# An FFN's down product and its eviction, two chunks behind the up product in place of one

## The chip, the cores and the metric

The kernel runs on one core of a Trainium2 chip. The metric is the device time of one execution in microseconds. Engines are named as in the profile: PE is TensorE (PEld its weight loads), ACT is ScalarE, DVE is VectorE, POOL is GpSimd, SP is SyncE, which here only issues DMAs.

## What is computed

The input `x` is 64 images of 55 x 55 tokens with 96 channels. Layer 0 is a depthwise convolution. Layer 1 adds a Fourier mixer and then an FFN to each token. The change touches only the order of work around the FFN:

```python
x = conv(x) * x + bias + x                            # layer 0
t = tokens(x)                                         # 3025 tokens per image
h = relu(bn(ln(t) @ w1.T))                            # 96 -> 192
X = fft(h, axis=tokens); y = ifft(gate(X)).real       # gate: diagonal weights and relu
t = t + bn(y @ w2.T)                                  # 192 -> 96
h = relu(qlinear(ln(t), W1, b1))                      # FFN up, 96 -> 384
t = t + qlinear(h, W2, b2)                            # FFN down, 384 -> 96
# qlinear multiplies in FP8 (5 exponent, 2 mantissa bits) and rounds its sums to FP16
```

## The kernel before

The convolution is a stage of its own and takes about the first 1.2 ms. Then `mixer_stage` works through the 64 images in a software pipeline: in pass `i` every engine does the forward transform of image `i` (`first`), the spectral part of image `i-1` (`second`), the inverse transform over rows and the residual of image `i-2` (`prep`), and the FFN of image `i-3` (`third`). Passes 0 to 3 and 63 to 66 are written out, 4 to 62 are a hardware loop. Passes 3 to 64 have `second`, `prep` and `third` together. Each engine has its own in-order list of instructions, written by hand in its own `part` function, and only semaphores tie them to each other.

A pass has two stages. In the first the forward transform and the gate run, with the FFN's transposes (L1054) at its end. The second is the one that the change touches. An image's 3025 tokens are laid out as 121 partitions x 25 columns, and the columns are cut into `NC` = 7 chunks of 4, 4, 4, 4, 3, 3, 3 (`CHUNK`); the spectrum's 31 pairs into 7 chunks of 5, 5, 5, 4, 4, 4, 4 (`MIXED`). Lines by chunk `c`:

- PE: `mix(c)` (L1034, L1036) multiplies the spectrum by w2 into PSUM bank `c % 2`; `up(c)` (L1078) is the FFN's first product into banks 4 to 6; `inverse(c)` (L1065) writes bank 2; `inverse_rows(c)` (L958) banks 0, 1 and 3 and is done three steps later (`LAG`); `down(c)` (L1094) is the FFN's second product, into bank 7, the only bank for it. Under `third`, `mix(0)` is done earlier, among the transposes.
- ACT evicts: `out_w2(c)` (L757) what mix wrote, `wide(c)` (L771) what up wrote as FP16 into `y16`, `out_inverse(c)` (L763) what inverse wrote, `narrow(c)` (L779) what down wrote into `z16`. `wide` and `narrow` wait for their target buffers as well as for PE.
- DVE: `residual(c)` (L885) adds what inverse_rows wrote to the token tile and waits for `o_ready`, because POOL reads the same tile `t2` for the image before; statistics of it (L800); then, for the FFN, bias and relu on `y16` (L924, three instructions) and the cast to FP8 in `hq` (L930). Between them stand the layer-norm roots of the next image.
- POOL adds the bias to `z16` (L675) and the token tile to that (L678), into `o_sb`, two buffers, freed by the store of two chunks before.
- SP stores `o_sb` (L646), and between chunks 1 and 2, and 4 and 5, the mixed spectrum (L634), which waits for out_inverse.

`down(c)` waits for `z_ready` of chunk c-1 (bank 7 has been evicted) and for `hq_ready` of chunk c:

```python
if c:
    pe.wait_ge(z_ready, b * NC + c)
...
pe.wait_ge(hq_ready, b * NC + c + 1)
```

Of the kernel before, what the change touches and what calls it, by code (L numbers as in the profile page):

```python
# [106 lines left out]
NC = 7  # L107
# [11 lines left out]
LAG = 3  # L119
EARLY = 3  # L120
ROOT_C = 3
TILE_AT = (0, 2, 4, 6, 7, 9, 10, 12)


# [166 lines left out]
def mixer_stage(nc, x1, p, a_d, g_d, out):  # L291
    with ExitStack() as ctx:
# [261 lines left out]
        def ring(b, c, n=NC):  # L554

            return b * n + max(c - 1, 0)
# [129 lines left out]
        def _(act):  # L686
            def root(s, b):
                act.wait_ge(ln_step[s], b * LN_STEPS + 5)
                nc.scalar.activation(rstd[s][:, :], sq[s][:, :], ACT.Sqrt).then_inc(root_ready[s], 1)
# [3 lines left out]
            def part(i, first, second, prep, third, more):  # L693
                def turn_out(c):
                    act.wait_ge(turned, i * NC + c + 1)
                    act.wait_ge(w1_done, i * HALVES + max(2 * (c - 1), 0))
                    n = CHUNK[c + 1] - CHUNK[c]
                    nc.scalar.activation(xnt[c % 2][:, 0:n, :],  # L698
                                         ps[0:C + 1, 4, :].rearrange("p (j t) -> p j t", j=JC)[:, 0:n, 0:U],
                                         ACT.Copy).then_inc(turned_used, 1)  # L700
# [10 lines left out]
                def gate_in(t):  # L711
                    p0, p1, _, hf = group(t)
                    xc = spectra(t)
                    xr, xi = xc[:, :, 0:Q // 2], xc[:, :, Q // 2:Q]
                    sv = spec[0:HH, hf, p0:p1, 0:Q // 2]
                    act.wait_ge(x_done, (i - 1) * TILES + t + 1)
                    act.wait_ge(s_ready, (i - 1) * TILES + max(t - 1, 0))
                    nc.scalar.activation(gate_buffer(gc, t), xr, ACT.Identity, bias=rb[:, hf:hf + 1],
                                         scale=rd[:, hf:hf + 1])
                    act.wait_ge(v_ready, (i - 1) * TILES + max(t - 1, 0))  # L720
                    nc.scalar.activation(gate_buffer(gq, t), xr, ACT.Identity, bias=ibias[:, hf:hf + 1],
                                         scale=idg[:, hf:hf + 1])
                    nc.scalar.activation(sv, xi, ACT.Abs, scale=idg[:, hf:hf + 1])
                    nc.scalar.activation(xr, xr, ACT.Abs, bias=rb[:, hf:hf + 1],
                                         scale=rd[:, hf:hf + 1]).then_inc(c_ready, 1)
# [5 lines left out]
                for h in range(HALVES + 2):  # L731
                    if first and 1 <= h <= HALVES:
                        relu(h - 1)
                    if first and h % 2 == 1 and h // 2 + 1 < NC:
                        turn_out(h // 2 + 1)
                    if second and h - 1 in TILE_AT:
                        gate_in(TILE_AT.index(h - 1))
                    if third and h == 2:
# [15 lines left out]
                def out_w2(c):  # L754
                    act.wait_ge(w2_done, (i - 1) * NC + c + 1)
                    p0, p1 = MIXED[c], MIXED[c + 1]
                    nc.scalar.activation(mixed[:, p0:p1, :].rearrange("p k c -> p (k c)"),  # L757
                                         ps[0:Q, c % 2, 0:(p1 - p0) * C], ACT.Copy).then_inc(w2_ready, 1)

                def out_inverse(c):  # L760
                    act.wait_ge(i_done, (i - 1) * NC + c + 1)
                    p0, p1 = MIXED[c], MIXED[c + 1]
                    nc.scalar.activation(mixed[:, p0:p1, :].rearrange("p k c -> p (k c)"),  # L763
                                         ps[0:Q, 2, 0:(p1 - p0) * C], ACT.Copy).then_inc(g_ready, 1)

                def wide(c):
                    b = i - 3
                    act.wait_ge(f1_done, b * NC + c + 1)
                    act.wait_ge(hq_ready, ring(b, c))
                    n = (CHUNK[c + 1] - CHUNK[c]) * U  # L770
                    nc.scalar.activation(y16[c % 2][:, :, 0:n], ps[:, 4:4 + FM, 0:n],  # L771
                                         ACT.Copy).then_inc(y16_ready, 1)

                def narrow(c):
                    b = i - 3
                    act.wait_ge(f2_done, b * NC + c + 1)
                    act.wait_ge(o_ready, ring(b, c))
                    n = CHUNK[c + 1] - CHUNK[c]
                    nc.scalar.activation(z16[c % 2][:, 0:n, :].rearrange("p j c -> p (j c)"),  # L779
                                         ps[0:U, 7, 0:n * C], ACT.Copy).then_inc(z_ready, 1)  # L780

                for c in range(NC + 1):
                    if second and c < NC:
                        out_w2(c)
                    if third and c < NC:
                        wide(c)
                    if second and c:
                        out_inverse(c - 1)
                    if third and c:
                        narrow(c - 1)  # L790
                    if more and c == ROOT_C - 1:
                        root(0, i + 1)

            run_all(act, part)

        @block.vector
        def _(dve):
# [24 lines left out]
            def inverse_root(s, b):  # L822

                dve.wait_ge(root_ready[s], b + 1)
                then(nc.vector.reciprocal(diff[s][:, :], rstd[s][:, :]), s, b, 6)
                then(nc.vector.tensor_tensor(var[s][:, :], diff[s][:, :], diff[s][:, :], ALU.mult), s, b, 7)
                then(nc.vector.tensor_tensor(var[s][:, :], var[s][:, :], sq[s][:, :], ALU.mult), s, b, 8)
                then(nc.vector.tensor_scalar(var[s][:, :], var[s][:, :], -0.5, 1.5, ALU.mult, ALU.add), s, b, 9)
                then(nc.vector.tensor_tensor(rstd[s][:, :], diff[s][:, :], var[s][:, :], ALU.mult), s, b, 10)
# [10 lines left out]
            def part(i, first, second, prep, third, more):  # L840
# [6 lines left out]
                def rows_out(h):  # L847
                    c = h // 2
                    dve.wait_ge(a_done, i * HALVES + h + 1)
                    if h % 2 == 0:  # L850
                        dve.wait_ge(a_stored[c % AR], slot_uses(i, c, AR) * 16)
                    at = 2 * (h % 2)
                    n = half(h)[1] - half(h)[0]
                    nc.vector.tensor_copy(arow[c % AR][:, at:at + n, :].rearrange("p j h -> p (j h)"),  # L854
                                         ps[0:M, 7, 0:n * H]).then_inc(a_ready, 1)
# [40 lines left out]
                for h in range(HALVES + 3):  # L896
                    if first and 2 <= h < HALVES + 2:
                        rows_out(h - 2)
                    if second and h - 2 in TILE_AT:
                        t = TILE_AT.index(h - 2)  # L900
                        gate(t)
# [12 lines left out]
                for c in range(NC + LAG):  # L914
# [17 lines left out]
                    if more and c < 4 - EARLY:  # L932
# [3 lines left out]
                        if n == 3:  # L936
                            variance(0, i + 1, last)
                    if more and c == ROOT_C:
                        inverse_root(0, i + 1)
# [7 lines left out]
        def _(pe):  # L947
            def part(i, first, second, prep, third, more):
# [65 lines left out]
                for h in range(HALVES + 2):  # L1014
                    if first and h >= 2:
                        rows(h - 2)
                    if second and h in TILE_AT:
                        columns(TILE_AT.index(h))
                    if first and h < HALVES:
# [62 lines left out]
                def down(c):  # L1082
                    b = i - 3
                    if c:
                        pe.wait_ge(z_ready, b * NC + c)
                    elif first:
                        pe.wait_ge(a_ready, (i + 1) * HALVES)
                    else:
                        pe.wait_ge(z_ready, b * NC)
                    pe.wait_ge(hq_ready, b * NC + c + 1)  # L1090
                    pe.sem_inc(pe_passed, 1)
                    for j in range(CHUNK[c + 1] - CHUNK[c]):
                        for m in range(FM):
                            last = nc.tensor.matmul(ps[0:U, 7, C * j:C * (j + 1)],  # L1094
                                                    hq[c % 2][:, m, j * U:(j + 1) * U], w2q[:, m, :],
                                                    start=(m == 0), stop=(m == FM - 1))
                    last.then_inc(f2_done, 1)

                for c in range(NC + LAG):
                    if second and c < NC and not (third and c == 0):  # L1100
                        mix(c)
                    if third and c < NC:
                        up(c)
                    if second and 1 <= c <= NC:
                        inverse(c - 1)
                    if prep and c >= LAG:
                        inverse_rows(c - LAG)
                    if third and 1 <= c <= NC:
                        down(c - 1)

            run_all(pe, part)


# [38 lines left out]
```

## Time and profile before

| | |
|---|---|
| median of 3 runs | 6206.72 us (6203.02 to 6210.03) |
| the profiled execution | 6218.28 us |
| its span, first to last instruction | 6216.1 us |
| mean granted clock of PE | 0.951 of full speed |
| PE busy | 5297.6 us, 85% |
| DVE busy | 4527.8 us, 73% |
| ACT busy | 3248.1 us, 52% |
| POOL busy | 1951.5 us, 31% |

All durations below come from the profiled execution. A busy PE is not PE at its peak, since its matmuls are pipelined and their ends are modelled. In a row of a timeline, what stands in brackets is the time that the engine sat idle before the row's first instruction and what released it; "issue" there means that the profile shows no releaser.

### The profile page before, as it was taken

To read this page: it belongs to the slowest core of one execution; us is meant where nothing else is said; L and a number is where in the kernel's file an instruction comes from. 1 tells how busy PE (TensorE), PEld (TensorE's weight loads), DVE (VectorE), ACT (ScalarE), POOL (GpSimd) and SP (SyncE) were. 2 spreads that over 40 slices of the span, in tenths; PEclk is the share of its full clock that TensorE was granted. 3 is DMA by queue.
4 is the path that set the end of the run, shared out by engine and by line. 5 is a ranking of instruction groups with operands and counts; after the bars stand their busy time and mean duration, and the time that the engine had idled before them with its cause. 6 is when DMAs were issued, how large, how long until landed. Compare 5 with 4: busy or idle time off the path is not lost. (4 is left out here: it accounts for less than half of the span.)

```text
span 6216.1 us, 136648 instructions
## 1 busy us (share of the span) xinstructions
PE 5297.6 (85%) x44298; PEld 4566.4 (73%) x44298; DVE 4527.8 (73%) x12660; ACT 3248.1 (52%) x6469; POOL 1951.5 (31%) x1924
## 2 busy tenths in 40 slices
PE   8999996488888888888888888888888888888887
PEld 8889996377777777777777777777777777777775
DVE  4555664457777777777777777777777777777776
ACT  0000000256666666666666666666666666666664
POOL 0000000123333333434333343334333333333343
PEclk9999998689999999999999999999999999999995
DMA  6665655355555555555555555555555555555552
GB/s 223 180 188 171 193 171 161 85 137 140 139 137 137 141 137 136 141 142 139 139 139 138 140 139 141 142 141 139 140 140 141 139 140 142 139 136 138 139 139 55
DMA packets 681435, 892.28 MB, mean 144 GB/s; under 512 B 240785, under 2 KB 629130, under 8 KB 659530
## 3 DMA queue, kind: packets, MB, share of 16 engines
q1 hardware_dynamic: 610124, 800.99, 50.7%
q10 hardware_dynamic: 71174, 89.35, 4.7%
q8 instruction: 100, 1.64, 0.1%
q14 instruction: 37, 0.30, 0.0%
HBM read 505.60 MB, written 384.61 MB: 143 GB/s over the span
## 5 line engine op out<-in xcount | busy, mean ns | idle before, releaser
L664 POOL TENSOR_TENSOR spec<-spec,gc 96x400 f32<-96x400 f32 (+1 forms) x512 | 488.7, 955 | 2473.3 <-DVE spec L864 2473.3
L1007 PEld LDWEIGHTS ps<-fb,acol 100*96 100x96 f32 x7936 | 778.8, 170 | 316.0 <-DVE gv L868 233.7
L1007 PE MATMUL ps<-fb,acol 100*96 100x100 f32 x7936 | 815.4, 257 | 124.2 <-DVE gv L868 116.2
L675 POOL TENSOR_TENSOR z<-z,b2q 121x384 f16<-121x384 f16 (+1 forms) x448 | 397.4, 887 | 1560.0 <-ACT z L779 1560.0
L989 PE MATMUL ps<-hid,fa 121*128 121x384 f32 (+1 forms) x1792 | 708.6, 477 | 187.5 <-DVE arow L854 106.7
L707 ACT ACTIVATE hid<-ps,rstd 121x192 f32<-121x192 f32 x1600 | 602.7, 432 | 482.8 <-PE ps L978 482.6
L1034 PE MATMUL ps<-w2t,spec 97*100 97x96 f32 x3968 | 718.2, 264 | 19.1 <-DVE spec L875 19.1
L259 DVE SCALAR_TENSOR_TENSOR xout<-cps,xin 114x351 f32<-114x351 f32 (+3 forms) x512 | 402.4, 786 | 443.0 <-PE cps L286 443.0
L1036 PE MATMUL ps<-w2t,spec 96*100 96x96 f32 x3968 | 702.3, 260 | 0.0
L667 POOL TENSOR_SCALAR gv<-gv 96x400 f32<-96x400 f32 (+1 forms) x512 | 663.9, 1297 | 106.4 <-DVE gv L868 106.3
L854 DVE COPY arow<-ps 128x384 f32<-128x384 f32 (+1 forms) x896 | 454.3, 507 | 323.9 <-PE ps L989 293.7
L282 PE MATMUL cps<-xin,toep 114*114 114x117 f32 (+3 forms) x3072 | 615.6, 283 | 85.2 <-DMA xin<-in_x 71.9
L978 PE MATMUL ps<-w1t,xnt 97*121 97x192 f32 x3200 | 680.7, 330 | 0.7 <-ACT xnt L698 0.7
L1094 PEld LDWEIGHTS ps<-w2q,hq 128*121 128x121 fp8e5 x4800 | 326.5, 139 | 420.3 <-issue 394.7
L924 DVE TENSOR_SCALAR y<-y,b1q 128x484 f16<-128x484 f16 (+1 forms) x1344 | 521.7, 444 | 120.2 <-ACT y L771 112.7
L771 ACT ACTIVATE y<-ps 128x1452 f16<-128x1452 f32 (+1 forms) x448 | 561.0, 1252 | 56.2 <-PE ps L1078 43.1
L1094 PE MATMUL ps<-w2q,hq 128*121 128x96 fp8e5 x4800 | 350.0, 222 | 269.3 <-issue 263.7
L1034 PEld LDWEIGHTS ps<-w2t,spec 97*100 97x100 f32 x3968 | 544.3, 176 | 39.6 <-issue 29.3
L286 PE MATMUL cps<-xin,toep 114*114 114x96 f32 (+1 forms) x3072 | 570.4, 268 | 0.0
L488 ACT ACT_TABLE_LOAD x1 | 1.3, 1283 | 1078.8 <-PEq L164 1078.8
L978 PEld LDWEIGHTS ps<-w1t,xnt 97*121 97x121 f32 x3200 | 514.7, 185 | 55.4 <-ACT xnt L698 1.0
L1036 PEld LDWEIGHTS ps<-w2t,spec 96*100 96x100 f32 x3968 | 537.2, 176 | 0.0
(101 smaller groups left out, 11296.9 us busy)
## 6 DMA issues: line engine op xcount, KB each, us to landing
a_d<-arow SPq DMA_DIRECT2D x256, 384.0 KB, 3.6
acol<-a_d SPq DMA_DIRECT2D x64, 1200.0 KB
grow<-g_d SPq DMA_DIRECT2D x128, 600.0 KB, 7.4
tok<-x_d SPq DMA_DIRECT2D x64, 1134.4 KB
t_res<-x_d SPq DMA_DIRECT2D x64, 1134.4 KB
acol<-a_d SPq DMA_DIRECT2D x64, 1125.0 KB
a_d<-arow SPq DMA_DIRECT2D x192, 288.0 KB, 5.1
xin<-in_x SPq DMA_DIRECT2D x256, 211.5 KB, 5.7
```

The costliest lines, as they stand in the source:

```text
L282: nc.tensor.matmul(o[0:GP, :], toep[0:GP, ch, GP:2 * GP], xs[:, pad:pad + cols], start=True, stop=False)
L286: last = nc.tensor.matmul(o[0:GP, 0:cols - step + pad], toep[0:GP, ch, 0:GP], xs[:, step + pad:], start=False, stop=True)
L667: nc.gpsimd.tensor_scalar(gate_buffer(gv, t), gate_buffer(gv, t), 0.0, None, ALU.max).then_inc(v_cut, 1)
L707: last = nc.scalar.activation(hid[h % 2][:, j, :], ps[0:U, 5 + h % 2, j * H:(j + 1) * H], ACT.Relu, scale=rstd[0][:, s0 + j:s0 + j + 1])
L771: nc.scalar.activation(y16[c % 2][:, :, 0:n], ps[:, 4:4 + FM, 0:n], ACT.Copy).then_inc(y16_ready, 1)
L924: last = nc.vector.tensor_scalar(y16[c % 2][:, m, 0:n], y16[c % 2][:, m, 0:n], b1q[:, m:m + 1], 0.0, ALU.add, ALU.max)
L978: last = nc.tensor.matmul(ps[0:U, 5 + h % 2, j * H:(j + 1) * H], xnt[c % 2][:, 2 * (h % 2) + j, :], w1t[:, :], start=True, stop=True)
L989: nc.tensor.matmul(ps[0:M, 7, 0:n * H], fa[:, :], hid[h % 2][:, 0:n, :].rearrange("p j h -> p (j h)"), start=True, stop=True).then_inc(a_d ...
L1007: last = nc.tensor.matmul(ps[0:HH, 2 - 2 * (t % 2) + n // 4, 128 * (n % 4):128 * (n % 4) + Q], acol[:, p0 + n, hf * HH:(hf + 1) * HH], fb[ ...
L1034: nc.tensor.matmul(o, spec[0:HH + 1, 0, p, :], w2t[0:HH + 1, 0, :], start=True, stop=False)
L1036: last = nc.tensor.matmul(o, spec[0:HH, 1, p, :], w2t[0:HH, 1, :], start=False, stop=True)
L1094: last = nc.tensor.matmul(ps[0:U, 7, C * j:C * (j + 1)], hq[c % 2][:, m, j * U:(j + 1) * U], w2q[:, m, :], start=(m == 0), stop=(m == FM - 1))
```

## The change

In ACT's `part` the loop over chunks gets one more step, and `narrow` is called two steps behind `wide` in place of one. In PE's `part` the call of `down` goes from the end of step `c` (chunk c-1) to the beginning of step `c` (chunk c-2). `EARLY_MIX` = 1 stands for the condition `c == 0`. DVE, POOL and SP are as before, and so are all waits and buffers.

```diff
--- before.py
+++ after.py
@@ -119,6 +119,7 @@
 LAG = 3
 EARLY = 3
 ROOT_C = 3
+EARLY_MIX = 1
 TILE_AT = (0, 2, 4, 6, 7, 9, 10, 12)
 
 
@@ -779,15 +780,15 @@
                     nc.scalar.activation(z16[c % 2][:, 0:n, :].rearrange("p j c -> p (j c)"),
                                          ps[0:U, 7, 0:n * C], ACT.Copy).then_inc(z_ready, 1)
 
-                for c in range(NC + 1):
+                for c in range(NC + 2):
                     if second and c < NC:
                         out_w2(c)
                     if third and c < NC:
                         wide(c)
-                    if second and c:
+                    if second and 1 <= c <= NC:
                         out_inverse(c - 1)
-                    if third and c:
-                        narrow(c - 1)
+                    if third and c >= 2:
+                        narrow(c - 2)
                     if more and c == ROOT_C - 1:
                         root(0, i + 1)
 
@@ -1097,7 +1098,9 @@
                     last.then_inc(f2_done, 1)
 
                 for c in range(NC + LAG):
-                    if second and c < NC and not (third and c == 0):
+                    if third and 2 <= c < NC + 2:
+                        down(c - 2)
+                    if second and c < NC and not (third and c < EARLY_MIX):
                         mix(c)
                     if third and c < NC:
                         up(c)
@@ -1105,8 +1108,6 @@
                         inverse(c - 1)
                     if prep and c >= LAG:
                         inverse_rows(c - LAG)
-                    if third and 1 <= c <= NC:
-                        down(c - 1)
 
             run_all(pe, part)
```

## Rows read from the trace of the kernel before

**Rows 1.** The page, busy time, share of the span and instructions of each engine.

```profile
PE 5297.6 (85%) x44298; PEld 4566.4 (73%) x44298; DVE 4527.8 (73%) x12660; ACT 3248.1 (52%) x6469; POOL 1951.5 (31%) x1924
```

**Rows 2.** Waits: engine, line, releaser: us in total, times, longest us.

```profile
ACT z L779 <- PE ps L1094: 421.3, 384, 3.7
PEld ps L1094 <- issue: 394.7, 446, 3.1
...
DVE t L885 <- POOL o_sb L678: 34.8, 62, 0.8
ACT mixed L763 <- PE ps L1065: 34.5, 79, 1.8
```

**Rows 3.** Windows: 60 passes, then single ones: us, busy by engine, PEclk, DMA.

```profile
1374.77:6014.88 4640.11, 3998.27 (x32881) 3342.18 (x32880) 3664.89 (x10861) 3038.69 (x6060) 1826.80 (x1801) 0.98 0.56 139
2621.19:2697.01 75.82, 65.03 (x550) 54.20 (x548) 61.04 (x182) 50.60 (x101) 30.29 (x31) 1.00 0.57 142
3550.65:3628.12 77.47, 66.70 (x550) 55.57 (x548) 61.01 (x182) 50.61 (x101) 30.31 (x31) 0.98 0.55 139
3003.59:3082.14 78.55, 68.08 (x550) 56.97 (x548) 61.03 (x182) 50.71 (x101) 30.40 (x31) 0.96 0.56 137
```

**Rows 4.** Timeline of PE, 3021 to 3043: start us, us, instructions, idle before.

```profile
3021.23 0.84 PE L1094 MATMUL ps<-w2q,hq 128*121 128x96 fp8e5 x12 [1.15 <-issue]
...
3025.52 0.82 PE L1094 MATMUL ps<-w2q,hq 128*121 128x96 fp8e5 x12
...
3029.47 0.82 PE L1094 MATMUL ps<-w2q,hq 128*121 128x96 fp8e5 x12
...
3034.19 0.68 PE L1094 MATMUL ps<-w2q,hq 128*121 128x96 fp8e5 x9 [0.60 <-issue]
...
3037.32 0.83 PE L958 MATMUL ps<-grow,ia 128*121 128x384 f32 x2
3037.99 0.66 PE L1094 MATMUL ps<-w2q,hq 128*121 128x96 fp8e5 x9
...
3042.09 0.68 PE L1094 MATMUL ps<-w2q,hq 128*121 128x96 fp8e5 x9 [2.19 <-issue]
```

**Rows 5.** Timeline of ACT, 3020 to 3030.

```profile
3020.51 0.56 ACT L763 ACTIVATE mixed<-ps 100x480 f32<-100x480 f32 x1
...
3024.18 1.38 ACT L771 ACTIVATE y<-ps 128x1452 f16<-128x1452 f32 x1
3025.45 0.56 ACT L763 ACTIVATE mixed<-ps 100x480 f32<-100x480 f32 x1
3026.39 0.49 ACT L779 ACTIVATE z<-ps 121x384 f16<-121x384 f32 x1 [0.37 <-PE ps L1094]
...
3028.30 1.08 ACT L771 ACTIVATE y<-ps 128x1089 f16<-128x1089 f32 x1
3029.28 0.48 ACT L763 ACTIVATE mixed<-ps 100x384 f32<-100x384 f32 x1
```

**Rows 6.** Timeline of DVE, 3020 to 3042.

```profile
3020.21 0.92 DVE L930 CAST hq<-y 128x1452 fp8e5<-128x1452 f16 x1
...
3039.31 1.63 DVE L924 TENSOR_SCALAR y<-y,b1q 128x363 f16<-128x363 f16 x3
3041.07 0.92 DVE L930 CAST hq<-y 128x1089 fp8e5<-128x1089 f16 x1
```

**Rows 7.** Windows of PE: us, busy (instructions), PEclk, DMA share, GB/s.

```profile
3041.00:3042.00 1.00, 0.00 (x0) 1.00 0.64 135
...
3043.00:3044.00 1.00, 1.00 (x4) 0.50 0.56 182
```

**Rows 8.** Timelines of POOL and of SP's DMA issues, 3030 to 3038.

```profile
3030.90 0.91 POOL L675 TENSOR_TENSOR z<-z,b2q 121x384 f16<-121x384 f16 x1 [1.37 <-ACT z L779]
3031.97 0.94 POOL L678 TENSOR_TENSOR o_sb<-t,z 121x384 f32<-121x384 f32 x1 [0.17 <-POOL z L675]
...
3037.05 0.73 POOL L678 TENSOR_TENSOR o_sb<-t,z 121x288 f32<-121x288 f32 x1 [0.84 <-DMA out<-o_sb]
...
3030.46 7.78 SPq L646 DMA_DIRECT2D out<-o_sb  x3
```

## Prediction

> **What bounds the kernel now.** I read the busy shares first: TensorE (PE) is busy 85% of the span, ScalarE (ACT) 52% [rows 1]. So a change is worth what it does to PE's waits. Then I cut the trace into passes of the mixer loop, from the first transpose of one pass to that of the next. Sixty passes take 4640.11 us, 77.34 us each. One with the clock at full speed throughout takes 75.82, one with a single stretch at half speed 77.47, one with two such stretches 78.55 [rows 3]. A half-speed stretch after the FFN thus costs 77.47 - 75.82 = 1.65 us, a second one 1.08, and the clock costs 77.34 - 75.82 = 1.52 us in the mean pass. Next the list of waits: PE's weight loads for the down product wait 394.7 us in all, and ACT's z eviction waits 421.3 us for the down product [rows 2]. Last, the timeline of the FFN stage of one pass. I call the start of the down product of chunk c D(c). D(1) is at 3021.23 after 1.15 us of idle PE, D(2) at 3025.52 and D(3) at 3029.47 with no idle, D(4) at 3034.19 after 0.60, D(5) at 3037.99 with none, D(6) at 3042.09 after 2.19 [rows 4]. The idle ones follow the FP8 casts of VectorE (DVE): cast(1) ends at 3020.21 + 0.92 = 3021.13, cast(6) at 3041.07 + 0.92 = 3041.99, each 0.1 us before its D [rows 6].
>
> **What the diff changes, engine by engine.** *PE: nothing.* down(c-1) stood last in step c; it now stands first in step c+1. Between these places lies no instruction, in the steps with inverse_rows too. The first mix left out under `third` is mix(0), with EARLY_MIX = 1 as before. So the wait that a later down product should hide (1.15 and 2.19 us) isn't covered by any new work of PE: nothing is gained there. DVE, POOL and SP keep their order too. *ACT: narrow(c) moves* from behind out_inverse(c) to behind out_inverse(c+1), past out_w2(c+2), wide(c+2) and out_inverse(c+1). It issues one instruction and no DMA. Instruction counts stay the same everywhere; all of the effect is in waits.
>
> **The wait that is added.** There is one PSUM bank (7) for z: down(c) waits for narrow(c-1). Before, narrow(c-1) came a whole chunk ahead (narrow(2) starts at 3026.39, D(3) at 3029.47 [rows 4, 5]). Now narrow(c-1) stands behind wide(c+1) and out_inverse(c), and these need up(c+1) and inverse(c), which are the work of PE just ahead of down(c). PE must stand still until ACT has gone through wide, out_inverse and narrow. Behind the waiting down product are queued mix(c+2), up(c+2), inverse(c+1), and for them ACT waits: the loop closes, and its length is the new step.
>
> Its length from rows. ACT's successive instructions overlap by 0.1 us (wide(3) lasts 1.38, the next starts 1.27 later [rows 5]), so out_inverse occupies 0.46 (five pairs) or 0.38 (four). For the handover ACT to PE I take 0.12 us, an estimate from the 0.10 between a cast's end and D(1) [rows 4, 6].
> - D(1): inv(1) starts at 3020.51, narrow(0) would start at 3020.97 and end at 3021.46, so D(1) = 3021.58, 0.35 later than now [rows 4, 5].
> - D(2): wide(3) starts 24.18 - 21.23 = 2.95 after D(1); plus 1.27 to inv(2), 0.46, narrow 0.49, handover 0.12 = 5.29. D(2) = 3026.87, 1.35 later. PE alone would take 25.52 - 21.23 = 4.29: it idles 1.00 us.
> - D(3): wide(4) starts 28.30 - 25.52 = 2.78 after D(2), plus 0.98 + 0.38 + 0.49 + 0.12 = 4.75 against 3.95 now. D(3) = 3031.62, 2.15 later, 0.80 idle.
> - D(4): again 4.75: 3036.37. Now it is 34.19 - 29.47 = 4.72, with DVE's 0.60 wait inside. So 2.18 later.
> - D(5): about 4.5, smaller tiles: 3040.9, 2.9 later, PE idle 0.7.
> - D(6) goes by DVE, not by this loop. Its chain is inverse_rows(3) on PE, residual(3), statistics, relu(6), cast(6). inverse_rows(3) starts 3.13 after D(4) (3037.32 - 3034.19), so at 3039.50, ends at 3040.33, and from its end to D(6) it is 42.09 - 38.15 = 3.94 now [rows 4, 6]. That would give 3044.27. relu(6) lasts 1.63 us now for three tiles, while POOL works beside it. In the new order POOL's adds for chunk 4 end earlier in it, and I take 0.2 off: D(6) = 3044.05, about 2.0 us later. The idle 2.19 ahead of it shrinks to 1.2, since PE reaches it later.
>
> So the stage grows by 2.0 us, bounds 1.5 (each handover 0.15 shorter) and 2.5 (relu and cast meet POOL worse). Of 0.35 + 1.00 + 0.80 + 0.70 + 0.03 (D(4)) added ahead of D(6), 0.9 is given back by DVE's wait being no longer the last.
>
> **What is behind the moved step.** POOL starts its two adds after narrow, so each o tile is ready one chunk later. DVE's residual(c) waits for it: already 34.8 us in all now, in 62 passes [rows 2]. The two adds take 32.91 - 30.90 = 2.0 us [rows 8]. o(1) ends at 3026.75 + 0.1 + 2.0 = 3028.9, and residual(1) follows only cast(3) and a root's steps; narrow(4) ends at 3040.8, o(4) with the smaller tiles at 3042.6, and residual(4) follows cast(6), due to end at 3043.9. So it is covered, by 1.3 us there. If that cover were gone, each microsecond would come back in D(6). SP stores tiles one chunk later, between the same two mixed stores. POOL's o(4) waits 0.84 us now for the store of o(2), issued at 3030.46, 6.6 us before [rows 8]; in the new order that store is issued at about 3033.8 and o(4) wants its buffer at 3041.8, 8 us on, so this wait vanishes. The last narrow is behind D(6) as before, and residual(6) comes about 1.9 late with the rest. Two last passes have no mix; there narrow(c-1) waits only for wide(c+1). I take 4 us for both together, bounds 0 and 11 (14 steps of 0.8).
>
> **The clock.** PE's granted clock is 1.00 while it idles before D(6) (busy 0.00 from 3041 to 3042) and 0.50, which is 1.2 GHz, from 3043 [rows 7]. The fall follows the longest idle time of the stage. In the new order that idle is 1.2 us instead of 2.19, and there are idle times of 1.0, 0.8, 0.8 and 0.7 ahead, with 3 to 4 us of work between them. I therefore expect this fall to go in most passes: of the mean 1.52 us per pass I keep 0.45 (falls at the end of the other stage), bounds 0 and 1.5. The Trainium skill ("TensorE: Matmul & The Clock Gate", A second HAM failure mode: psum-queue depth-cycling) speaks against this: it reports a kernel in which frequent micro-idles at the handover of PSUM banks made the clock swing between its two levels. By that rule the change, which puts such a handover ahead of each down product, would add stretches at 1.2 GHz instead of removing one; the trace of before has only the reverse pattern, a fall after one long idle. The sum by it is the second rival's.
>
> **Sum.** New mean pass: 75.82 + 2.0 + 0.45 = 78.27, against 77.34: +0.93. There are 62 passes with all parts: +58 us; with the last two +62. The profiled execution took 6218.28 us (span 6216.1), so it would take 6280; the median of the runs is 11.6 lower, which gives 6268 us.
>
> **Rivals.**
> 1. *The waits are covered (within 0.2%).* The clock gives everything back: 75.82 + 1.7 + 0 = 77.5, +0.2 per pass, about 6216 to 6219. For: the fall before the second stage never occurs in passes where the first is absent among those that I looked at. Against: it needs both ends of my bounds. 0.12.
> 2. *The clock swings.* The new idle times keep the falls of before or add one: 75.82 + 2.0 + 1.52 = 79.34, +2.0 per pass, +124 us, 6335. With one more stretch (1.65) it would be 6430. For: PE idles before five of seven down products. Against: each idle is shorter than the one that now precedes a fall. 0.17.
> 3. *Faster.* ACT no longer stands waiting for the down product with out_w2 and wide queued behind it (421.3 us [rows 2]). If these are what PE and DVE wait for, wide comes earlier, casts too, and D(6) with them. It decides from the point where the stage grows by less than 77.34 - 75.82 = 1.52 us while the falls go. With a growth of 0.9 the pass would be 76.7, -0.6, 6170. Against: ACT's out_w2 and wide start the moment PE has finished mix and up, and its out_inverse waits only 34.5 us for PE in all [rows 2], so narrow holds nobody up now. 0.09.
> That the down product does not move on PE is no rival but certain from the diff; it is in my forecast, which has 0.62.
>
> Differences under 0.2% (12 us) can't be told from no change here. Slower by more: 0.62 + 0.17 = 0.79; within 0.12; faster 0.09. The range of 8 in 10: from 6205 (growth 1.5, no falls) to 6350 (growth 2.0 to 2.3 with all falls kept).
>
> **What would show it.** In the profile after: PE's idle before the down product released by ACT's z eviction, at D(2), D(3) and D(5), about 1.0, 0.8 and 0.7 us where D(2), D(3), D(5) have none now; steps of 4.75 us where they are 3.95; ACT's own wait for the down product nearly gone; the idle before D(6) near 1.2; POOL's o never waiting for a store; full-clock passes of 77.8 us. I am wrong in the loop if D(2) to D(4) come without idle, wrong in DVE's part if residual waits for POOL, and wrong in the clock if 0.5 still shows after D(6).

## The result and the profile after

The changed kernel takes 6295.33 us (median of four runs, 6290.77 to 6303.37), the kernel before 6208.38 beside it: ratio 1.0132, 95% interval 1.0100 to 1.0165. It is slower. The forecast was slower by 1.0%, 6268 us in 6205 to 6350. The profiled execution of the changed kernel took 6290.77 us (span 6288.9), that of before 6218.28, so 72.5 us lie between the two traces. The medians are 87 us apart, because the profiled execution of before was above its median and that of the changed kernel below its own.

All line numbers from L282 on are one higher than before. The instruction counts of the five engines are the same. The windows of the changed kernel, cut like those of [rows 3] (59 passes, then one without a half-speed stretch, one with the common short one, one with the rare long one):

```profile
1372.84:6003.94 4631.10, 3952.56 (x32334) 3257.24 (x32332) 3597.83 (x10680) 2955.63 (x5959) 1798.59 (x1771) 0.98 0.55 137
3650.13:3727.80 77.67, 65.57 (x550) 53.96 (x548) 61.08 (x182) 49.95 (x101) 30.48 (x31) 1.00 0.56 139
3727.80:3806.09 78.29, 66.89 (x550) 55.24 (x548) 61.09 (x182) 50.15 (x101) 30.50 (x31) 0.98 0.55 138
3570.19:3650.13 79.94, 68.69 (x550) 56.38 (x548) 60.51 (x182) 50.05 (x101) 30.35 (x31) 0.96 0.54 135
```

The mean pass is 4631.10 / 59 = 78.49 us against 77.34, 1.15 more; times 60 that is 69 of the 72.5 us. A pass at full clock has 77.67 against 75.82, 1.85 more. Loss of the clock: 78.49 - 77.67 = 0.82 us per pass against 1.52.

The common short half-speed stretch lies around the end of the forward transform and adds 78.29 - 77.67 = 0.62 us. The rare long one begins 0.6 to 0.8 us after D(1), the start of the down product of chunk 1, and adds 79.94 - 77.67 = 2.27 us. In the 60 passes 3 to 62 of the changed kernel's trace the first comes 37 times, the second 12 times, and none comes at D(6). In the kernel before, 23 stretches lie around the end of the forward transform, 39 at D(6) and none at D(1). These counts and those below go by where the granted clock falls in the trace: "at D(6)" is from 1 us ahead of it to 4 us behind it.

The waits, with those of [rows 2] among them, show the exchange. One line of before stands beside them, what ACT waited in front of out_w2:

```profile
ACT mixed L757 <- PE ps L1036: 387.2, 386, 7.0
```

After:

```profile
ACT mixed L758 <- PE ps L1037: 796.8, 386, 7.0
...
PEld ps L1095 <- issue: 553.8, 448, 2.9
...
PE ps L1095 <- ACT z L780: 263.0, 304, 1.9
...
ACT z L780 <- PE ps L1095: 97.4, 66, 3.8
...
DVE t L886 <- POOL o_sb L679: 46.4, 62, 0.8
```

PE now waits 263.0 us in all for the z eviction, a releaser that before did not appear for it. ACT waits 97.4 us for the down product where it waited 421.3, and what it saved it spends in front of out_w2 (796.8 against 387.2). Residual's wait for POOL is 46.4 against 34.8.

The down products of the full-clock pass that starts at 3650.13, PE's timeline:

```profile
3661.39 0.84 PE L1095 MATMUL ps<-w2q,hq 128*121 128x96 fp8e5 x12 [0.21 <-issue]
3667.06 0.84 PE L1095 MATMUL ps<-w2q,hq 128*121 128x96 fp8e5 x12 [1.52 <-ACT z L780]
3670.68 0.83 PE L959 MATMUL ps<-grow,ia 128*121 128x384 f32 x2
3672.37 0.84 PE L1095 MATMUL ps<-w2q,hq 128*121 128x96 fp8e5 x12 [0.85 <-ACT z L780]
...
3677.14 0.85 PE L1095 MATMUL ps<-w2q,hq 128*121 128x96 fp8e5 x12 [0.65 <-ACT z L780]
...
3681.93 0.68 PE L1095 MATMUL ps<-w2q,hq 128*121 128x96 fp8e5 x9 [0.65 <-ACT z L780]
...
3686.46 0.68 PE L1095 MATMUL ps<-w2q,hq 128*121 128x96 fp8e5 x9 [0.57 <-ACT z L780]
...
3689.43 0.68 PE L1095 MATMUL ps<-w2q,hq 128*121 128x96 fp8e5 x9 [1.04 <-DVE hq L931]
```

Five of seven wait for ACT, the last for the cast. ACT around D(2) shows why: wide, out_inverse and narrow follow each other without a gap, and the down product starts 3672.37 - (3671.73 + 0.49) = 0.15 us after narrow ends.

```profile
3670.00 1.38 ACT L772 ACTIVATE y<-ps 128x1452 f16<-128x1452 f32 x1
3671.28 0.56 ACT L764 ACTIVATE mixed<-ps 100x480 f32<-100x480 f32 x1
3671.73 0.49 ACT L780 ACTIVATE z<-ps 121x384 f16<-121x384 f32 x1
```

Offsets from D(0), us. In the kernel before, D(0) is this row, in the pass of [rows 4]:

```profile
3015.94 0.84 PE L1094 MATMUL ps<-w2q,hq 128*121 128x96 fp8e5 x12 [0.21 <-issue]
```

| | D(1) | D(2) | D(3) | D(4) | D(5) | D(6) |
|---|---|---|---|---|---|---|
| before | 5.29 | 9.58 | 13.53 | 18.25 | 22.05 | 26.15 |
| predicted | 5.64 | 10.93 | 15.68 | 20.43 | 25.0 | 28.11 |
| after | 5.67 | 10.98 | 15.75 | 20.54 | 25.07 | 28.04 |

### The profile page after: what moved, and what is told of

It is laid out like the page before. It is cut to its first block and busy times, and to the rows that moved or that the text cites. A ratio compares the mean times of both kernels' runs of the same rounds, so it can differ in the third digit from the quotient of the medians.

```text
span 6288.9 us, 136648 instructions
## 1 busy us (share of the span) xinstructions
PE 5299.6 (84%) x44298; PEld 4518.1 (72%) x44298; DVE 4526.7 (72%) x12660; ACT 3212.6 (51%) x6469; POOL 1949.5 (31%) x1924
## 5 line engine op out<-in xcount | busy, mean ns | idle before, releaser
L1008 PEld LDWEIGHTS ps<-fb,acol 100*96 100x96 f32 x7936 | 750.3, 165 | 318.1 <-DVE gv L869 234.0
L676 POOL TENSOR_TENSOR z<-z,b2q 121x384 f16<-121x384 f16 (+1 forms) x448 | 378.2, 844 | 1753.8 <-ACT z L780 1753.7
L1008 PE MATMUL ps<-fb,acol 100*96 100x100 f32 x7936 | 790.7, 253 | 126.2 <-DVE gv L869 116.4
L1095 PEld LDWEIGHTS ps<-w2q,hq 128*121 128x121 fp8e5 x4800 | 309.6, 138 | 553.8 <-issue 553.8
L1095 PE MATMUL ps<-w2q,hq 128*121 128x96 fp8e5 x4800 | 352.6, 222 | 349.5 <-ACT z L780 263.0
L925 DVE TENSOR_SCALAR y<-y,b1q 128x484 f16<-128x484 f16 (+1 forms) x1344 | 537.6, 456 | 148.4 <-ACT y L772 140.9
L758 ACT ACTIVATE mixed<-ps 100x384 f32<-100x384 f32 (+1 forms) x448 | 234.2, 523 | 796.8 <-PE ps L1037 796.8
```

The costliest lines, as they stand in the source:

```text
L925: last = nc.vector.tensor_scalar(y16[c % 2][:, m, 0:n], y16[c % 2][:, m, 0:n], b1q[:, m:m + 1], 0.0, ALU.add, ALU.max)
L1008: last = nc.tensor.matmul(ps[0:HH, 2 - 2 * (t % 2) + n // 4, 128 * (n % 4):128 * (n % 4) + Q], acol[:, p0 + n, hf * HH:(hf + 1) * HH], fb[ ...
L1095: last = nc.tensor.matmul(ps[0:U, 7, C * j:C * (j + 1)], hq[c % 2][:, m, j * U:(j + 1) * U], w2q[:, m, :], start=(m == 0), stop=(m == FM - 1))
```

## The experiments

Theory: the position of narrow on ACT sets the step, since one PSUM bank holds z and PE must wait until ACT has gone through what stands ahead of narrow. Rivals: late o tiles cost; the clock swings; the down product's own lateness costs. In what follows, a filler is a group of six transposes of the identity matrix on PE whose result nobody reads.

**PE's half of the diff does nothing.** The changed kernel with ACT's loop of before has, on all five engines, the same lists of instructions as the kernel before, with the same waits. The two traces agree with that: PE's 44298 matmuls, DVE's 12660 and POOL's 1924 instructions stand in the same order with the same operands, and only ACT's order differs. So nothing of the result comes from the new place of `down` in PE's code.

**Narrow one eviction earlier.**

```diff
                     if third and c < NC:
                         wide(c)
+                    if third and c >= 2:
+                        narrow(c - 2)
                     if second and 1 <= c <= NC:
                         out_inverse(c - 1)
-                    if third and c >= 2:
-                        narrow(c - 2)
```

> The changed kernel with ACT's narrow(c) between wide(c+2) and out_inverse(c+1), so one eviction (0.46 or 0.38 us) less stands between PE's last product and the z eviction that the next down product waits for. PE, DVE, POOL and SP as in the changed kernel; z is still evicted more than 3 us later than in the kernel before. Theory (the loop through ACT's order sets the step): steps of 2.78 + 0.98 + 0.49 + 0.12 = 4.37 us in place of 4.78, D(1) bound by the cast again, D(6) about 0.6 us later than before in place of 1.9; ratio to before 1.000, 0.996 to 1.005, with a clock term like that of the changed kernel. Rival (what costs is that o tiles, stores and with them DVE's residual come a chunk late): that lateness is nearly all kept, so 1.012. Rival (any placement behind wide costs the same, since PE waits for ACT at all): 1.010 to 1.013.

Measured: ratio 1.0145 (1.0122 to 1.0169), as slow as the changed kernel. By time alone this looks like the rival "any placement costs the same". The trace says otherwise:

```profile
3120.55 0.84 PE L1095 MATMUL ps<-w2q,hq 128*121 128x96 fp8e5 x12 [0.40 <-ACT z L780]
...
3124.95 0.84 PE L1095 MATMUL ps<-w2q,hq 128*121 128x96 fp8e5 x12 [0.27 <-ACT z L780]
...
3137.55 1.14 PE L1095 MATMUL ps<-w2q,hq 128*121 128x96 fp8e5 x9 [2.12 <-issue]
```

The step is 3124.95 - 3120.55 = 4.40 us, with 4.37 expected. D(6) stands 27.06 after D(0), 0.9 later than before, 1.0 earlier than in the changed kernel. The step is as expected and the ratio is not: D(6) was to come 0.6 us later, and PE idles 2.12 us ahead of it, with a half-speed stretch there in 59 of 60 passes. Ten passes from 2078.47 take 784.69 us; the theory's sum had left out that this stretch would come back. The next run takes the clock out.

**The same with a filler ahead of D(6).**

```diff
+                    if c == NC - 1:
+                        pe.wait_ge(y16_ready, (b + 1) * NC)
+                        pe.sem_inc(pe_passed, 1)
+                        for _ in range(FILL):          # FILL = 6
+                            nc.tensor.transpose(ps[0:U, 4, 0:U], ident[0:U, 0:U], ident[0:U, 0:U])
                     pe.wait_ge(hq_ready, b * NC + c + 1)
```

> The kernel with narrow between wide and out_inverse, which took 1.0145 of before though its stage grew by 0.9 us only, plus the six transposes that nobody reads ahead of the last down product, where PE idles 2.12 us in it. Theory: its surplus is the half-speed stretch, which falls in every pass there (78.39 us) and would cost 1.7: with the filler the pass is 76.7 to 77.3, ratio 0.990 to 1.000. Rival (late o tiles or another wait that the stage's trace does not show): it stays at 1.010 or more.

Measured: 0.9978 (0.9962 to 0.9995). Windows of ten passes each, in the columns of [rows 3], first without the filler:

```profile
2078.47:2863.16 784.69, 673.54 (x5481) 553.58 (x5480) 619.88 (x1811) 501.39 (x1010) 298.58 (x301) 0.98 0.56 137
```

and with it:

```profile
2293.86:3061.62 767.76, 662.15 (x5541) 547.43 (x5540) 619.69 (x1811) 501.32 (x1010) 298.74 (x301) 1.00 0.57 140
```

No stretch is left at D(6). The pass is 76.78 us at full clock, 0.96 over the 75.82 of before: the surplus of 1.7 us was the clock. So the position of narrow has a graded price, 1.85 us behind out_inverse and 0.96 behind wide, and the two kernels are equally slow by two different sums.

**Narrow two evictions earlier**, between out_w2 and wide:

```diff
                     if second and c < NC:
                         out_w2(c)
+                    if third and c >= 2:
+                        narrow(c - 2)
                     if third and c < NC:
                         wide(c)
```

> The changed kernel with ACT's narrow(c) between out_w2(c+2) and wide(c+2), two evictions further ahead. Theory: the z eviction ends 2.3 + 0.4 + 0.5 = 3.2 us after the down product, before PE needs bank 7 (3.95), so no down product waits for ACT; wide comes 0.4 us later, but the casts hang on DVE's other work at D(1), D(4) and D(6), so the stage is as before: ratio 1.000, 0.997 to 1.003. If wide's delay reaches the casts: 1.003 to 1.006. Rival of the late o tiles: z is still about 1.5 us later than before, a third of the changed kernel's delay, so about 1.004.

Measured: 0.9822 (0.9798 to 0.9846). A full-clock pass has 74.30 us, 1.5 less than before:

```profile
3104.31:3178.61 74.30, 65.20 (x550) 54.27 (x548) 60.06 (x182) 49.66 (x101) 30.48 (x31) 1.00 0.58 145
```

This is the quicker kind: in some others at full clock D(4) waits 0.93 us in place of 0.17, and the pass has 75.07. A part of the gain is the clock, since 23 stretches come at D(6) in 60 passes, where before had 39. That no down product waits for ACT is as expected, but the gain was expected by no theory. The trace puts 1.08 of the 1.5 ahead of D(1), which comes 4.21 after D(0) where it was 5.29: cast(1) starts earlier.

```profile
3115.58 0.84 PE L1095 MATMUL ps<-w2q,hq 128*121 128x96 fp8e5 x12 [0.21 <-issue]
...
3119.79 0.84 PE L1095 MATMUL ps<-w2q,hq 128*121 128x96 fp8e5 x12
```

The timeline of DVE in the kernel before, between the variance and cast(1):

```profile
3017.60 0.78 DVE L818 TENSOR_TENSOR var<-var,sq 121x25 f32<-121x25 f32 x1
3018.42 0.18 DVE L819 TENSOR_SCALAR sq<-var 121x25 f32<-121x25 f32 x1
3018.72 1.35 DVE L924 TENSOR_SCALAR y<-y,b1q 128x484 f16<-128x484 f16 x3
```

that of POOL beside it:

```profile
3017.39 0.95 POOL L675 TENSOR_TENSOR z<-z,b2q 121x384 f16<-121x384 f16 x1 [11.72 <-ACT z L779]
3018.50 0.91 POOL L678 TENSOR_TENSOR o_sb<-t,z 121x384 f32<-121x384 f32 x1 [0.17 <-POOL z L675]
```

and DVE with narrow behind out_w2, where POOL starts at 3119.30 only:

```profile
3117.25 0.19 DVE L819 TENSOR_TENSOR var<-var,sq 121x25 f32<-121x25 f32 x1
3117.47 0.18 DVE L820 TENSOR_SCALAR sq<-var 121x25 f32<-121x25 f32 x1
3117.78 0.86 DVE L925 TENSOR_SCALAR y<-y,b1q 128x484 f16<-128x484 f16 x3
```

In the kernel before, DVE's add of the variance starts 0.21 us after POOL's first add and ends at 3018.38, 0.04 after it: 0.78 us for an operation of 0.19. The relu group beside POOL's second add has 1.35 against 0.86. The Trainium skill ("SBUF — State Buffer", SBUF: two separate sides) says that VectorE and GpSimd share a pair of ports under an exclusive lock, which a VectorE operation with two inputs in SBUF needs against a GpSimd operation that reads SBUF, and that the one that comes second is blocked for the whole instruction of the other. DVE's add has two such inputs, `var` and `sq`. By that rule, begun second, it can't end before POOL's, and the trace agrees (0.04 us after it).

**POOL alone made late**, in the kernel before:

```diff
                         pool.wait_ge(z_ready, b * NC + c + 1)
+                        if c == 0:
+                            pool.wait_ge(hq_ready, b * NC + 2)
```

> The kernel before, in which POOL's adds for chunk 0 wait until DVE has ended cast(1); everything else as it is. It gives the lateness of POOL alone that the changed kernel has too. Theory (POOL's adds hold DVE's variance and relu(1): an add of 0.78 us instead of 0.19 and a relu group of 1.35 instead of 0.86 stand beside them in the trace): cast(1) comes 1.0 us earlier, D(1) waits 0.1 us instead of 1.15, the pass is 1.0 to 1.5 us shorter, ratio 0.980 to 0.988. Rival (the 1.5 us that the variant with narrow behind out_w2 gained come from ACT's order itself): 1.000, or over it for the added wait.

Measured: 0.9826 (0.9803 to 0.9849). POOL starts at 3357.45, released by cast(1), and this full-clock pass has 74.94 us. PE's D(0) and D(1), 4.20 us apart, the second without idle, and POOL's start:

```profile
3341.99:3416.93 74.94, 65.03 (x550) 54.20 (x548) 61.60 (x182) 50.62 (x101) 30.58 (x31) 1.00 0.58 144
...
3353.26 0.84 PE L1096 MATMUL ps<-w2q,hq 128*121 128x96 fp8e5 x12 [0.21 <-issue]
3357.46 0.84 PE L1096 MATMUL ps<-w2q,hq 128*121 128x96 fp8e5 x12
...
3357.45 0.91 POOL L677 TENSOR_TENSOR z<-z,b2q 121x384 f16<-121x384 f16 x1 [13.38 <-DVE hq L932]
```

So lateness of POOL is no cost here but a gain. At full clock it is 75.82 - 74.94 = 0.88 us; the mean pass is 75.33 against 77.34, so about half of the 2.0 us is the clock, with 9 stretches at D(6) in 60 passes in place of 39. The idle time ahead of D(6) is 2.2 us as before, so its length alone doesn't decide whether the clock falls. The changed kernel has POOL's lateness too (cast(1) ends 3664.59 + 0.92 - 3661.39 = 4.12 after D(0), 5.19 before), and can't use it, because D(1) waits until 5.67 for z.

```profile
3664.59 0.92 DVE L931 CAST hq<-y 128x1452 fp8e5<-128x1452 f16 x1
```

**A filler in the kernel before**, the same six transposes ahead of D(6):

> The kernel before, with six transposes of the identity into bank 4 (about 0.8 us, results read by nobody) ahead of PE's wait for the last down product, where PE idles 2.19 us. No other engine's work changes. Theory of the clock (the half-speed stretch after the FFN follows that idle time): PE idles about 1.4 us there, the stretch goes in most passes, the mean pass falls from 77.3 to 76.3: ratio 0.988 to 0.993 though work is added. Rival (the stretch comes from the pass as a whole, or of its phase): 1.000. Rival (filler delays the down product): over 1.000.

Measured: 0.9887 (0.9864 to 0.9910). Ten passes take 760.64 us, 76.06 each, against 77.34: work added, time won, as forecast for the clock. No stretch comes at D(6) in the 60 passes, where before had 39; the 27 that are left are around the end of the forward transform.

```profile
3045.34:3805.98 760.64, 660.55 (x5541) 553.64 (x5540) 610.68 (x1811) 506.62 (x1010) 303.97 (x301) 0.99 0.57 142
```

**Useful work in place of the filler**, in the kernel before:

```diff
-                    if prep and c >= LAG:
+                    if prep and c >= LAG and not (third and c > NC):
                         inverse_rows(c - LAG)
+                    if prep and third and c == NC:
+                        inverse_rows(NC - 2)
+                        inverse_rows(NC - 1)
                     if third and 1 <= c <= NC:
                         down(c - 1)
```

> The kernel before, with the rows products 5 and 6 ahead of the last down product (they stood behind it), where PE idles 2.19 us. Theory: 1.2 us of work move into the idle time, so PE reaches the next stage 1.2 us earlier, and the shorter idle time takes the half-speed stretch away in most passes (1.0 us on the mean): 2.0 to 2.2 us of 77.3 per pass, ratio 0.978 (0.972 to 0.985). Rival (DVE, not PE, sets the start of the next stage, by residual(6) and the variance): 0.985 to 0.990, the clock's part alone.

Measured: 0.9796 (0.9776 to 0.9816), with passes of about 75.05 us: 0.8 from the covered work (1.2 stood in the expectation) and the rest from the clock, which falls in 3 of the 60 passes only. The rows products 4 to 6, and the last down product behind them:

```profile
3437.68 1.64 PE L958 MATMUL ps<-grow,ia 128*121 128x288 f32 x6
3440.55 0.68 PE L1094 MATMUL ps<-w2q,hq 128*121 128x96 fp8e5 x9 [1.23 <-issue]
3441.25 0.65 PE L969 MATMUL ps<-ident,tok 121*97 121x121 f32 x4
```

**The down product really two chunks behind**, ACT as in the changed kernel:

```diff
-                    if third and 2 <= c < NC + 2:
-                        down(c - 2)
                     if second and c < NC and not (third and c < EARLY_MIX):
                         mix(c)
 ...
                     if prep and c >= LAG:
                         inverse_rows(c - LAG)
+                    if third and 2 <= c < NC + 2:
+                        down(c - 2)
```

> ACT as in the changed kernel, but PE calls down(c-2) at the end of step c, so that the down product really moves behind mix(c+2), up(c+2), inverse(c+1) and the rows product, and its z eviction follows it at once as in the kernel before. Theory: bank 7 is free a whole step ahead again, so PE never waits for the z eviction; the waits of 1.15 us (cast(1)) and 0.60 us (cast(4)) are covered by a step of PE's work; DVE then bounds the stage: from residual(0) to the end of cast(6) it has 16.1 us with 0.8 idle, so D(6) comes 1.5 to 2.6 us earlier than before, and half a row product less stands behind it. Ratio to before 0.965 to 0.985. Rival (a down product two chunks behind costs by itself: late o tiles hold DVE's residual, and hq's two buffers hold the cast): 1.00 to 1.02, with residual waiting for POOL in the list of waits.

Measured: 0.9596 (0.9572 to 0.9620), 60 passes in 4384.69 us, 73.08 each. These passes, and PE's D(2), D(3) and D(6) in one:

```profile
1380.60:5765.29 4384.69, 3905.49 (x32883) 3285.78 (x32880) 3708.15 (x10861) 3032.75 (x6060) 1824.99 (x1801) 0.99 0.59 147
...
3298.89 0.82 PE L1095 MATMUL ps<-w2q,hq 128*121 128x96 fp8e5 x12
...
3302.84 0.82 PE L1095 MATMUL ps<-w2q,hq 128*121 128x96 fp8e5 x12
...
3315.28 0.68 PE L1095 MATMUL ps<-w2q,hq 128*121 128x96 fp8e5 x9 [1.58 <-DVE hq L931]
```

Six of the seven down products start without idle and steps are 3.95 us again. The rival (two chunks behind is too late) falls, although residual's wait for POOL grows to 78.3 us in all. The same order of ACT that costs 1.3% with PE's unchanged list gains 4% when PE's list moves with it. How much of the 4% is the covered waits, how much POOL's later adds and how much the clock (3 stretches at D(6) in 60 passes) no run here separates.

**And the last rows product ahead of the last down product:**

```diff
-                    if prep and c >= LAG:
+                    if prep and c >= LAG and not (third and c > NC + 1):
                         inverse_rows(c - LAG)
+                    if prep and third and c == NC + 1:
+                        inverse_rows(NC - 1)
```

> The kernel with the down product really two chunks behind on PE (0.960 of before), and rows product 6 ahead of the last down product, where PE idles 1.58 us. Theory: 0.5 us more of PE's work is covered, pass 72.2 in place of 72.7: ratio 0.953, 0.950 to 0.957. Rival (the start of the next stage now goes by DVE, whose residual(6) waits 1.2 us for POOL's last o tile): 0.960 again.

Measured: 0.9585 (0.9565 to 0.9605). The full-clock pass shrinks from 72.72 to 72.43 us, 0.3 of the 0.5 expected. The two ratios overlap, so by them this step can't be told from none. It is the fastest of the runs, 5942.22 us against 5957.35.

**Where the clock still falls in the changed kernel.** First the filler of before D(6) in it:

> The changed kernel with six transposes of the identity (0.8 us, read by nobody) ahead of PE's wait for the last down product, where it idles 1.04 us. Theory: no half-speed stretch follows that wait in the changed kernel, so there is nothing to win: ratio to before as the changed kernel, 1.010 to 1.015. Rival (the half-speed stretches left in it come from the FFN stage): 1.000 to 1.005.

Measured: 1.0141 (1.0121 to 1.0161): nothing won, as expected, so its half-speed stretches don't follow D(6). Yet their places change: 45 around the end of the forward transform and 7 behind D(1), where the changed kernel has 37 and 12. Then ahead of the last product of the forward transform:

```diff
                 def rows(h):
+                    if third and h == HALVES - 1:
+                        pe.wait_ge(turned_used, (i + 1) * NC)
+                        pe.sem_inc(pe_passed, 1)
+                        for _ in range(FILL):
+                            nc.tensor.transpose(ps[0:U, 4, 0:U], ident[0:U, 0:U], ident[0:U, 0:U])
                     pe.wait_ge(hid_ready, i * HALVES + h + 1)
```

> The changed kernel with the same six transposes ahead of PE's last product of the forward transform, where it idles 1.19 us for ACT's hid just before the FFN's transposes. Theory: the stretches left in the changed kernel (mean pass 78.49 against 77.67 at full clock) follow this wait and the one for the transposes; the filler takes most of them away: mean pass 77.7 to 78.0, ratio 1.003 to 1.008. Rival (they come by the pass's length, whatever fills the waits): 1.010 to 1.015.

Measured: 1.0184 (1.0161 to 1.0207), slower than the changed kernel. Expected was 1.003 to 1.008: a miss. The short stretches at the end of the forward transform are gone, but 29 of the 60 passes now have one behind D(1), where 12 had. PE's timeline at D(1), where the twelve matmuls take 1.19 us in place of 0.84:

```profile
3282.01 1.19 PE L1101 MATMUL ps<-w2q,hq 128*121 128x96 fp8e5 x12 [1.52 <-ACT z L781]
```

and windows of a pass with such a stretch and of one without:

```profile
3345.41:3425.35 79.94, 69.31 (x557) 57.11 (x555) 60.66 (x182) 50.12 (x101) 30.41 (x31) 0.96 0.54 135
3505.57:3583.27 77.70, 66.21 (x557) 54.73 (x555) 61.11 (x182) 50.02 (x101) 30.54 (x31) 1.00 0.56 139
```

From 3283 to 3284 the granted clock is 0.50. Such a stretch adds 79.94 - 77.70 = 2.24 us. A third filler tests whether the 1.52 us ahead of D(1) is the cause:

```diff
+                    if c == 1 and second:
+                        for _ in range(FILL):
+                            nc.tensor.transpose(ps[0:U, 3, 0:U], ident[0:U, 0:U], ident[0:U, 0:U])
                     if c:
                         pe.wait_ge(z_ready, b * NC + c)
```

With both fillers:

> The changed kernel with both fillers of six transposes: the one ahead of the last product of the forward transform, which took away the half-speed stretches there but left some 2.4 us long ones in every second pass, right behind D(1), and a second one ahead of D(1), where PE idles 1.52 us for the z eviction. Theory (the wait that the change lengthens to 1.52 us is itself a place where the clock falls): no stretch is left, mean pass 77.7, ratio 1.003 to 1.006. Rival (the falls find another place again): 1.010 or more.

Measured: 1.0052 (1.0035 to 1.0068), and with the one ahead of D(1) alone:

> The changed kernel with the filler ahead of D(1) alone. Theory: the stretches behind D(1), one in some seven passes of the changed kernel and 1.7 us each, go; those behind the end of the forward transform (0.6 us) stay: mean pass 78.2 to 78.4, ratio 1.009 to 1.013. If the fillers work as one: 1.004.

Measured: 1.0078 (1.0055 to 1.0101), under the expected 1.009 to 1.013, though the interval reaches into it. Ten of its passes have 78.08 us each, a little under the expected 78.2, and all 60 have 77.98. What the expectation had wrong is the price: the stretch behind D(1) comes in 12 of 60 passes of the changed kernel and adds 2.27 us, not in one of seven at 1.7. Windows of ten passes, with both fillers:

```profile
2065.93:2843.05 777.12, 668.72 (x5602) 553.74 (x5600) 611.16 (x1811) 500.21 (x1010) 305.31 (x301) 1.00 0.56 139
```

and with the one:

```profile
3324.56:4105.34 780.78, 670.29 (x5543) 553.32 (x5540) 611.15 (x1811) 501.34 (x1010) 305.23 (x301) 0.99 0.56 138
```

With both there is no half-speed stretch in any of the 60 passes, and the pass is 77.71 us. Against the 75.82 of before this is the change's price without the clock, 1.89 us. With the one alone, 27 stretches around the end of the forward transform are left and none behind D(1).

## Why the prediction was right, and where it was off

- *PE's list is unchanged by the diff*: right, shown by the lists of instructions and by both traces.
- *The loop through ACT*: right. All six offsets are within 0.11 us of those predicted; steps of 4.77 and 4.79 us where 4.75 stood; the graded price and the run with the real two chunks confirm the cause. The handover is 0.15 us, not 0.12.
- *D(6) by DVE, idle 1.2 us*: 1.04. The stage grows by 1.89 and the pass by 1.85 where 2.0 stood; over 60 passes that is 9 us less than predicted.
- *Residual and POOL covered*: right, its wait grew by 12 us in all; no store held POOL's o.
- *The end*: from the first transpose of pass 63 to the end, the span is 6216.1 - 6014.88 = 201.2 us before and 6288.9 - 6083.70 = 205.2 after, 4.0 more. There the prediction had 4 for the last two passes and 0.93 each for passes 63 and 64, 6 together.
- *The fall behind D(6) goes*: right, the granted clock is 1.00 from 3689 to 3692, and none of the 60 passes has a stretch there.
- *0.45 us per pass left for the clock*: this is the term that was mis-sized. It is 0.84 over passes 3 to 62. What was reckoned with, the stretches around the end of the forward transform, is nearly of the size that stood: 37 of 60 at 0.62 us make 0.38 per pass. The stretch behind D(1), 12 of 60 at 2.27 us, makes 0.45 and stood at nothing. I had myself raised the idle time ahead of D(1) from 1.15 to 1.5 us without listing it among the waits that can drop the clock. So a part of the second rival happened. The rule of the Trainium skill ("TensorE: Matmul & The Clock Gate", A second HAM failure mode: psum-queue depth-cycling) about micro-idles at the handover of banks, which I had weighed low, fits that place in part: the clock falls behind a handover, but only in 12 of 60 passes with the same idle times, and no stretch begins behind the handovers at D(2) to D(5), with 0.85 to 0.57 us idle each.
- *What was said for the first rival*, that the fall before the FFN never comes without the one behind D(6), holds in the kernel before (23 passes with both, 16 with the latter alone), but not in the changed one, where it comes 37 times without the other.
- *Not seen at all*: the change takes POOL's adds away from DVE's variance and relu(1), worth 1.08 us at cast(1). It did not harm the sum, since z sets D(1) here, but it made my expectation for narrow behind out_w2 wrong by 1.8%.

The 60th pass of the changed kernel, one with a stretch behind D(1), is this window:

```profile
6003.94:6083.70 79.76, 68.59 (x550) 56.29 (x549) 60.59 (x182) 50.05 (x101) 30.34 (x31) 0.96 0.52 132
```

The forecast of 6280 for the profiled execution, against 6290.77, is short by 10.8 us. The 60 passes take 6083.70 - 1372.84 = 4710.86 us, 70.75 more than before where 60 x 0.93 = 56 stood: 15 too little, since 23 us of clock were missing and 9 of the stage were too many. The end has 2 less than predicted, and 2 less lie ahead of the first FFN pass (1372.84 against 1374.77). That the sum comes so near is in part luck, as these errors have opposite signs. The median, 6295.33, is 27 us over the forecast of 6268. The other 16 come from a correction that didn't carry over: the profiled execution of before lay 11.6 us above its median, that of the changed kernel 4.6 below.

Open stays what decides in which passes the clock falls. In the changed kernel PE idles 1.52 us ahead of D(1) in all 60 passes, and the clock falls behind it in 12. A wait of about 2.2 us ahead of D(6) comes with a fall in 39 of 60 passes of the kernel before and in 9 with POOL's adds late. Nor is it known why the stretches at the end of the forward transform come in 37 passes of the changed kernel and in 23 before. The lengths of the passes differ between these kernels, and whether that is the cause was not tested. That a second PSUM bank for z would make ACT's order free was not tried either: all eight banks are taken.

## What to carry over

When a product is written in one bank, the eviction and the next product are one chain through two engines' orders: compare the instruction lists of both engines before believing that a diff "moves" something, and add up all that stands ahead of the eviction on its engine. Move both ends together or neither: here the same two chunks on one engine cost 1.3% and on both gain 4%. Split off the clock before comparing variants, by comparing passes at full clock, and count the falls over many passes, since two kernels of equal time can be 1 us per pass apart beneath it.

## What the runs showed of the chip

- Six transposes that nobody reads, 0.8 us in an idle time of 2.19 us of PE, shorten the kernel by 1.1%, because the stretches at 1.2 GHz at D(6) go (39 of 60 passes before, none with the transposes).
- At D(6), with the idle time ahead of it, the clock falls in none of 60 passes at 1.04 us (changed kernel), in 3 at 1.58 (the real two chunks), in 59 at 2.12 (narrow behind wide), in 39 at 2.19 (before), and in 9 at 2.2 (POOL late); behind D(1) it falls in 12 at 1.52. So the length of one wait doesn't tell it alone, and filling one place can move the fall to the next (1.0184 in place of 1.0132).
- A DVE add of 0.19 us takes 0.78 beside a POOL add, and ends with it. Keeping POOL off that stretch shortens the kernel by 1.7%: 0.88 us of a full-clock pass, the rest by fewer falls of the clock.
